# Weighted scatter of the second expert layer's tiles, and a last stage that reads plain arrays and adds on TensorE

**Trace summary.** How to read it: one execution, slowest core, us unless ns; L and a number is a source line. 1 busy time by engine, 2 the same in 40 slices (tenths; PEclk the granted TensorE clock), 3 DMA queues, 4 the chain that set the end, 5 groups by cost and what they waited for, 6 DMA issues and landing times. The chain is left out here.

```text
span 2582.9 us, 30746 instructions
## 1 busy us (share of the span) xinstructions
PE 2278.2 (88%) x10175; PEld 1646.3 (64%) x10176; DVE 1183.4 (46%) x1908; ACT 766.7 (30%) x1319; POOL 720.9 (28%) x603
## 2 busy tenths in 40 slices
PE   6995999898999999999999999999968763999980
PEld 4673344357877788988789898877744442666640
DVE  3233788667465443434543434444826543111114
ACT  4221566513222222222332222222233221222211
POOL 0002566544124411212221111212623433000006
PEclk8997999998999999999999999999988775999995
DMA  6537566241344544233353233345360312421216
GB/s 260 208 135 223 144 164 164 57 157 41 129 154 178 191 147 159 106 135 130 141 204 132 109 130 130 127 164 218 121 210 21 106 45 115 181 65 65 65 49 211
DMA packets 115839, 354.60 MB, mean 137 GB/s; under 512 B 9680, under 2 KB 10064, under 8 KB 99280
## 3 DMA queue, kind: packets, MB, share of 16 engines
q1 hardware_dynamic: 92320, 284.64, 32.5%
q0 software_dynamic: 16080, 54.28, 5.9%
q10 hardware_dynamic: 7360, 14.68, 1.5%
HBM read 236.43 MB, written 117.00 MB: 137 GB/s over the span
## 5 line engine op out<-in xcount | busy, mean ns | idle before, releaser
L1254 POOL TENSOR_TENSOR e_w_lo<-e_w_raw,e_w_hi 128x512 fp32r<-128x512 f32 x192 | 263.2, 1371 | 940.9 <-ACT e_w_hi L1471 940.8
L1315 PE MATMUL e_h<-e_x_hi,e_w_hi 128*128 128x512 f32 (+1 forms) x1024 | 365.4, 357 | 27.2 <-DVE e_w_lo L1582 15.1
L1316 PE MATMUL e_h<-e_x_lo,e_w_hi 128*128 128x512 f32 (+1 forms) x1024 | 363.3, 355 | 0.0
L1317 PE MATMUL e_h<-e_x_hi,e_w_lo 128*128 128x512 f32 (+1 forms) x1024 | 363.3, 355 | 0.0
L1592 DVE CAST e_g_hi<-e_g_raw 128x640 fp32r<-128x640 f32 (+1 forms) x192 | 96.5, 502 | 546.8 <-ACT e_g_raw L1463 546.0
L1354 PE MATMUL e_y<-e_w_hi,e_g_hi 128*128 128x512 f32 x832 | 330.0, 397 | 2.7 <-POOL e_w_lo L1254 2.5
L1355 PE MATMUL e_y<-e_w_lo,e_g_hi 128*128 128x512 f32 x832 | 324.8, 390 | 0.0
L1356 PE MATMUL e_y<-e_w_hi,e_g_lo 128*128 128x512 f32 x832 | 324.3, 390 | 0.0
L1463 ACT ACTIVATE e_g_raw<-e_h,e_b_sb 128x512 f32<-128x512 f32 (+1 forms) x256 | 156.1, 610 | 459.1 <-PE e_h L1317 446.0
L1315 PEld LDWEIGHTS e_h<-e_x_hi,e_w_hi 128*128 128x128 f32 x1024 | 195.7, 191 | 58.5 <-DVE e_w_lo L1582 13.0
L1471 ACT ACTIVATE e_w_hi<-e_w_raw 128x512 fp32r<-128x512 f32 x192 | 121.3, 632 | 372.7 <-PE e_y L1356 367.3
(11 more groups left out here) (295 smaller groups left out, 3172.1 us busy)
## 6 DMA issues: line engine op xcount, KB each, us to landing
e_w_raw<-in_w SPq DMA_DIRECT2D x96, 1024.0 KB, 6.9
dispatch<-e_bproj SPq DMA_DIRECT2D x8, 4096.0 KB, 18.0
qk_parts<-a_parts SPq DMA_DIRECT2D x16, 1024.0 KB, 4.3
a_stacks<-qk_parts SPq DMA_DIRECT2D x32, 512.0 KB, 8.4
wmod_sb<-in_wmod SPq DMA_DIRECT2D x12, 1024.0 KB, 8.5
e_wgu<-in_wgu SPq DMA_DIRECT2D x8, 1408.0 KB, 13.6
dispatch<-zero_rows POOLq DMA_DIRECT2D x10, 1024.0 KB, 10.4
ctx_t<-dispatch SPq DMA_DIRECT2D x8, 1280.0 KB, 7.0
```

The costliest lines, as they stand in the source:

```text
L1254: pool.tensor_tensor(w2l[:, c % 2, :], w2_raw[:, c // GROUP % 2, c % GROUP, :], w2h[:, c % 2, :].bitcast(F32), ALU.subtract).then_inc(w2_s ...
L1315: pe.matmul(out, wh[:, c, :], xh[:, c, rows], start=(c == 0), stop=False)
L1316: pe.matmul(out, wh[:, c, :], xl[:, c, rows], start=False, stop=False)
L1317: mm = pe.matmul(out, wl[:, c, :], xh[:, c, rows], start=False, stop=(c == KC - 1))
```

**Old kernel.**

| | us |
|---|---|
| time, median of 3 runs | 2593.36 (2593.17 to 2596.05) |
| profiled execution, its own time | 2584.52 |
| span of its profile | 2582.9 |
| TensorE busy | 2278.2 (88% of the span) |
| VectorE busy | 1183.4 (46%) |
| ScalarE busy | 766.7 (30%) |
| GpSimd busy | 720.9 (28%) |
| mean granted TensorE clock | 0.927 of full speed |

**Computes.**

```python
def _L1_ffn_ref(x, Wr, Wg, Wu, Wd):          # x: (4, 512, 512), 8 experts of inner width 352
    router_logits = jnp.einsum('bsh,he->bse', x, Wr)
    probs = jax.nn.softmax(router_logits.astype(jnp.float32), axis=-1)
    topk_w, topk_idx = jax.lax.top_k(probs, 2)
    topk_w = topk_w / jnp.sum(topk_w, axis=-1, keepdims=True)
    onehot = jax.nn.one_hot(topk_idx, E, dtype=topk_w.dtype)
    combine = jnp.einsum('bsk,bske->bse', topk_w, onehot)
    g = jnp.einsum('bsh,ehi->besi', x, Wg)
    u = jnp.einsum('bsh,ehi->besi', x, Wu)
    h = jax.nn.silu(g) * u
    y = jnp.einsum('besi,eih->besh', h, Wd)
    return jnp.einsum('bse,besh->bsh', combine.astype(x.dtype), y)
...
    h = _layernorm(x, axis=-1) * (1 + ca) + sa
    x = x + ga * _L1_attn_ref(h)
    h = _layernorm(x, axis=-1) * (1 + cb) + sb
    x = x + gb * _L1_ffn_ref(h, L1_ffn_Wr, L1_ffn_Wg, L1_ffn_Wu, L1_ffn_Wd)
    return x
```

**Patch.** Two new arrays in DRAM are added. `row_info` holds for each row of `dispatch1` its weight and the number of its place (c * 2048 + token), `results1` holds 2 x 2048 rows, one for each choice and token. At the start of attention and routing, SyncE fills `row_info` with a place that lies out of bounds, once GpSimd has made it. GpSimd scatters weight and place of each row into `row_info` by 32 more indirect DMAs, 8 bytes a row: those of the first three batches in the attention stage, behind the scatter of the rows, those of the last at the start of the experts' stage. The experts' stage loads 1 KB of `row_info` for each tile, ScalarE multiplies by the weight in the copy out of PSUM that it made before, and the store is an indirect DMA into `results1`, where rows that belong to no token are dropped. The last stage loads `results1` by eight plain DMAs of 1 MB on SyncE's queue, TensorE adds the two rows of a token by two float32 products with the identity, VectorE gates them out of PSUM and adds the residual, and the output is stored by two tiles instead of four. The gates are loaded on ScalarE's queue instead of SyncE's.

```diff
@@ -75,6 +75,9 @@
 
 
         self.dispatch1 = nc.dram_tensor("dispatch1", (E * T + SPARE * P, D), F32, kind="Internal").ap()
+
+        self.row_info = nc.dram_tensor("row_info", (E * T + SPARE * P, 2), F32, kind="Internal").ap()
+        self.results = nc.dram_tensor("results1", (2 * T, D), F32, kind="Internal").ap()
         self.qk_parts = nc.dram_tensor("qk_parts", (QUADS, B, 4, P, S), F32, kind="Internal").ap()
         self.v_rows = nc.dram_tensor("v_rows", (B, P, TB, D), F32, kind="Internal").ap()
 
@@ -951,6 +954,7 @@
         self.scatter_row = k.sb(f"{name}_scatter_row", [P, 2, NT], U32, stack=stack)
         assert T % P == 0
         self.gather_row = k.sb(f"{name}_gather_row", [P, 2, NT], U32, stack=stack)
+        self.info = k.sb(f"{name}_info", [P, 2, NT, 2], stack=stack)
 
 
 class Scatter:
@@ -1837,6 +1841,8 @@
         self.onehot, self.total, self.incl, self.rows_of = (
             sb(n, [P, E, 2, TB]) for n in ("onehot", "total", "incl", "rows_of"))
         self.row = sb("row", [P, 2, TB])
+        self.ids, self.nowhere = sb("ids", [P, 2, NT], I32), sb("nowhere", [P, 2 * (E * NT + SPARE)], I32)
+        self.ids_done, self.info_cleared = k.sem("rt1_ids_done"), k.sem("rt1_info_cleared")
         self.base = sb("base", [P, E])
         self.psum = k.ps("rt1_count_psum", [P, 2, E * self.PLACES], st)
         self.iota_done, self.consts = k.sem("rt1_iota_done"), k.sem("rt1_consts")
@@ -1844,6 +1850,7 @@
             k.sem(f"rt1_{n}") for n in ("exp_in", "exp_out", "onehot_done", "counted", "rows_done"))
         self.steps, self.step_done = 0, k.sem("rt1_step_done")
         self.scattered = [k.sem(f"rt1_scattered{i}") for i in range(2)]
+        self.info_scattered = k.sem("info_scattered")
 
     def step(self, dve, ins):
         self.steps += 1
@@ -1866,6 +1873,17 @@
         pool.memset(self.running[:, :, 0:1], 0.0).then_inc(self.consts, 1)
         pool.affine_select(out=self.earlier[:, :], in_=self.earlier[:, :], compare_op=ALU.is_gt, fill=0.0,
                            base=0, pattern=[[1, P]], channel_multiplier=-1).then_inc(self.consts, 1)
+
+
+        pool.iota(self.nowhere[:, :], [[0, 2 * (E * NT + SPARE)]], base=1 << 20, channel_multiplier=0).then_inc(self.ids_done, 1)
+        pool.iota(self.ids[:, :, :], [[T, 2], [P, NT]], base=0, channel_multiplier=1).then_inc(self.ids_done, 1)
+        pool.wait_ge(self.ids_done, 2)
+        pool.tensor_copy(self.routing.info[:, :, :, 1].bitcast(I32), self.ids[:, :, :]).then_inc(self.ids_done, 1)
+
+    def clear_info(self, eng):
+        eng.wait_ge(self.ids_done, 1)
+        eng.dma_start(self.k.row_info.rearrange("(p n) d -> p (n d)", p=P), self.nowhere[:, :].bitcast(F32)
+                      ).then_inc(self.info_cleared, 16)
 
     def begin(self, dve):
         dve.wait_ge(self.iota_done, 3)
@@ -1901,7 +1919,7 @@
         self.step(dve, dve.tensor_tensor(both, self.best[:, :, 0], self.best[:, :, 1], ALU.add))
         self.step(dve, dve.reciprocal(inv, both))
         for c in range(2):
-            self.step(dve, dve.tensor_tensor(self.routing.weight[:, c, b * TB:(b + 1) * TB], self.best[:, :, c], inv,
+            self.step(dve, dve.tensor_tensor(self.routing.info[:, c, b * TB:(b + 1) * TB, 0], self.best[:, :, c], inv,
                                              ALU.mult))
 
     def count(self, pe, b):
@@ -1948,6 +1966,19 @@
                     in_=norm.h_tile(b, i), in_offset=None, bounds_check=self.k.dispatch1.shape[0] - 1, oob_is_err=False,
                 ).then_inc(self.scattered[b % 2], 16)
 
+    def scatter_info(self, pool, b):
+        pool.wait_ge(self.ids_done, 3)
+        pool.wait_ge(self.info_cleared, 16)
+        for i in range(TB):
+            t = b * TB + i
+            for c in range(2):
+                pool.indirect_dma_start(
+                    out=self.k.row_info,
+                    out_offset=bass.IndirectOffsetOnAxis(ap=self.routing.gather_row[:, c, t:t + 1], axis=0),
+                    in_=self.routing.info[:, c, t, :], in_offset=None, bounds_check=self.k.row_info.shape[0] - 1,
+                    oob_is_err=False,
+                ).then_inc(self.info_scattered, 16)
+
     def wait_scattered(self, eng, b):
         eng.wait_ge(self.scattered[b % 2], 32 * TB * (b // 2 + 1))
 
@@ -2041,6 +2072,7 @@
                 norm2.load_gate(sp, 0)
                 norm2.load_mod(sp, 0)
                 router.load(sp)
+                route.clear_info(sp)
                 combine.load_shared(sp, EARLY)
                 norm1.load_gate(sp, EARLY)
                 weights.load_first(sp)
@@ -2071,7 +2103,9 @@
                     norm2.scale(pool, b)
                     if b > 0:
                         route.scatter(pool, b - 1, norm2)
+                        route.scatter_info(pool, b - 1)
                 route.scatter(pool, B - 1, norm2)
+                pool.wait_ge(route.info_scattered, 32 * TB * (B - 1))
                 for b in (B - 2, B - 1):
                     route.wait_scattered(pool, b)
 
@@ -2269,7 +2303,7 @@
             eng.dma_start(self.gate_up[:, rows, :], self.k.ins["wgu"][:, rows, :]).then_inc(self.others_loaded, 16)
 
 
-def experts1(k, weights, tile_expert):
+def experts1(k, routing, weights, tile_expert):
 
 
 
@@ -2286,6 +2320,7 @@
     x_in, x_out = [sem(f"x_loaded{i}") for i in range(2)], [sem(f"y_stored{i}") for i in range(2)]
     xt_full, xt_taken, g_full, u_full, silu_done, h_ready = (
         sem("xt_full"), sem("xt_taken"), sem("g_full"), sem("u_full"), sem("silu_done"), sem("h_ready"))
+    info_in, info_scattered = [sem(f"info_loaded{i}") for i in range(2)], k.sem("info_scattered")
     ht_full, ht_taken, y_full, y_taken = sem("ht_full"), sem("ht_taken"), sem("y_full"), sem("y_taken")
     with ExitStack() as st:
         def sb(n, shape, dtype=F32):
@@ -2297,6 +2332,7 @@
         h = sb("h", [P, 2, INNER])
         ht = sb("ht", [P, 2, NCH, P])
         y_sb = sb("y", [P, 2, D])
+        info = sb("info", [P, 2, 2])
         pt = k.ps("e1_xt_psum", [P, KC, P], st)
         pgu = k.ps("e1_gu_psum", [P, 4, D], st)
         ph = k.ps("e1_ht_psum", [P, 4, P], st)
@@ -2333,6 +2369,12 @@
                         sp.wait_ge(xt_full, 2 * q + p - 1)
                     sp.dma_start(x[:, p, :], rows(sp, k.dispatch1, q, p)).then_inc(x_in[p], 16)
 
+                def load_info(q, p, first=False):
+
+                    if not first:
+                        sp.wait_ge(x_out[p], 16 * q)
+                    sp.dma_start(info[:, p, :], rows(sp, k.row_info, q, p)).then_inc(info_in[p], 16)
+
                 load(0, 0, first=True)
                 load(0, 1, first=True)
 
@@ -2341,17 +2383,38 @@
                 weights.load_others(sp, range(weights.FIRST + 2, weights.FIRST + 4))
                 load(1, 1)
                 weights.load_others(sp, range(weights.FIRST + 4, E))
+                sp.wait_ge(info_scattered, 32 * NT)
+                load_info(0, 0, first=True)
+                load_info(0, 1, first=True)
                 with sp.Fori(2, LAST[0]) as q:
                     load(q, 0)
+                    load_info(q - 1, 0)
                     load(q, 1)
+                    load_info(q - 1, 1)
                 load(*LAST)
+                load_info(LAST[0] - 1, 0)
+                load_info(LAST[0] - 1, 1)
+                load_info(*LAST)
 
             @block.gpsimd
             def _(pool):
                 def store(q, p):
-                    pool.wait_ge(y_taken, 2 * q + p + 1)
-                    pool.dma_start(rows(pool, k.dispatch1, q, p), y_sb[:, p, :]).then_inc(x_out[p], 16)
-
+
+                    wait_alone(pool, y_taken, 2 * q + p + 1, k.passed)
+                    pool.indirect_dma_start(
+                        out=k.results, out_offset=bass.IndirectOffsetOnAxis(ap=info[:, p, 1:2].bitcast(U32), axis=0),
+                        in_=y_sb[:, p, :], in_offset=None, bounds_check=k.results.shape[0] - 1, oob_is_err=False,
+                    ).then_inc(x_out[p], 16)
+
+
+                for t in range(NT - TB, NT):
+                    for c in range(2):
+                        pool.indirect_dma_start(
+                            out=k.row_info,
+                            out_offset=bass.IndirectOffsetOnAxis(ap=routing.gather_row[:, c, t:t + 1], axis=0),
+                            in_=routing.info[:, c, t, :], in_offset=None, bounds_check=k.row_info.shape[0] - 1,
+                            oob_is_err=False,
+                        ).then_inc(info_scattered, 16)
                 with pool.Fori(0, LAST[0]) as q:
                     store(q, 0)
                     store(q, 1)
@@ -2439,7 +2502,8 @@
                 def take_y(q, p):
                     act.wait_ge(y_full, 2 * q + p + 1)
                     act.wait_ge(x_out[p], 16 * q)
-                    act.copy(y_sb[:, p, :], py[:, :]).then_inc(y_taken, 1)
+                    act.wait_ge(info_in[p], 16 * (q + 1))
```

(90 more changed lines are left out.)

**Predicted.** The prediction took GpSimd's 32 gathers to bound the last stage, and TensorE after the change. Its terms, -20 + 13 + 2.7 + 5.8 + 6 = +7.5 us, gave 2601 us, range 2587 to 2613.

**After the run.** The kernel needs nearly the same time, 0.44% more.

| | before | after |
|---|---|---|
| time, median of 9 runs, us | 2592.67 (2585.42 to 2596.29) | 2605.38 (2594.71 to 2606.44) |
| ratio, 95% interval | | 1.0044 (1.0028 to 1.0059) |
| profiled execution, its own time, us | 2584.52 | 2604.21 |
| span of its profile, us | 2582.9 | 2602.5 |
| mean granted TensorE clock | 0.927 | 0.931 |

The kernel is slower by 0.44%, which is 11 us of 2593. It is worked out from the starts of the same instructions in both traces.

A forecast was written before the change was run, and what follows sets the result against it.

The forecast's parts named there:

- Last stage, gathers of GpSimd replaced by plain loads and TensorE's sums: Last stage: TensorE instead of GpSimd's 32 gathers sets the pace, the end comes near 2563 instead of 2582.9, 20 us gained.
- the first load: Last stage: the first batch of the plain loads lands near 2527 us, in a stage that starts at 2517.3.
- one of GpSimd's gathers starts every 1.26 us: Last stage before the change: 32 gathers bind it, one starting every 1.26 us, the last at 2566.27.
- SyncE held back by GpSimd's table: Attention and routing: SyncE waits for the table before issuing shared rows and weights; modulation rows behind them come late, 13 us lost.
- the 2 us that TensorE had in hand: Attention and routing: modulation rows come some 14 us later, of which TensorE's slack takes 2 us.
- Eight scatters more for each batch on GpSimd: Attention and routing: 10.3 us more each batch; one delays gating by 2.7 us, another's delay the last row scatters by 5.8.
- The last scatters beside the weights: Experts' stage: the last eight information scatters meet seven experts' weight load, the first result waits, TensorE stalls about 6 us.

**Why the prediction was right, and which of its terms were not.**

The forecast was 2601 us, slower, with 20 us gained in the last stage and 27.5 us lost ahead of it. Measured were 2605.38 us against 2592.67, a ratio of 1.0044 (1.0028 to 1.0059). Its direction and its kind of reasoning held: a gain at the end, given back by new waits in stages ahead of it. That the number is so near is partly luck. The experts' stage lost 16 us more than forecast, while the traced stretches behind GpSimd's first scaling in the second layer sum to +26.7 us in one trace of the kernel after and to +19.8 in another, against +7.5 forecast and 12.7 between the medians. With one trace of the kernel before, of an execution 8 us under its median, that rest cannot be placed.

The main cause of the slower time is a term that the forecast put at 6 us. The eight indirect scatters that write 8 bytes for each row of the last batch run while the weights of seven experts are loaded, and the load falls from 424 to 111 GB/s for some 14 us. TensorE then waits 11.98 us for the third tile's rows and 6.16 us for the first result to be taken, and the experts' stage takes 342.0 us instead of 319.8. With those eight scatters left out, and the fourth batch's results with them, the stage took 328.1 us and the kernel's time was that of before (ratio 1.0002, 0.9986 to 1.0017). With rows of 64 bytes instead of 8, all scatters in place and the fill of the array moved later, the stage took 328.2 us, against 341.8 with the later fill alone. The changed kernel's own stage was 342.0 and 339.4 us in two traces, so 11 to 14 us of the 20 to 22 are the slowed load.

Point by point:

- Last stage, gathers of GpSimd replaced by plain loads and TensorE's sums, forecast -20 us: -17.8 us (65.6 to 47.8). TensorE's 64 instructions took 29.9 us, where 28 and some 3 for a start at half clock were forecast; the clock was granted at 0.50 of full speed in the 7 us before them, at 0.70 over the first 8 us and at 1.00 after. What was mis-sized is the first load: the first batch came 12.8 us into the stage and not 9.7. The trace has 136 GB/s in its row from 2554 to 2560 us (the loads' issue begins at 2554.66) and 394 in the next. The reading that one of GpSimd's gathers starts every 1.26 us leaves out two that took 5.2 us each; the start of the last, 2566.27, was right, and the sum does not suffer.
- SyncE held back by GpSimd's table, so that the second batch's modulation rows come late, forecast +13 us: +8.9 us. The mechanism was right. With the fill issued later, the time from GpSimd's first scaling to its second, which needs these rows, went back from 47.3 to 38.3 us, and the kernel's time fell by 8.4 us. The size was not: the second scaling came 10 us later than before, and not 14. The forecast's own 14 us less the 2 us that TensorE had in hand are also 12 and not 13, which would have made the total +6.5.
- Eight scatters more for each batch on GpSimd, forecast +2.7 and +5.8 us: +3.4 us up to the last routing (+1.1 in a second trace), and +6.0 us to the last batch's row scatters (23.7 us behind the last routing instead of 17.7). These held. Not forecast was that the barrier behind them comes later too: from the last row scatter's issue to the experts' first product there are 15.0 us instead of 11.1. In four other traces there are 13.1 to 13.6, with rows of 64 bytes and with the last eight scatters left out too. What makes up these 2 to 4 us stays open.
- The last scatters beside the weights, forecast +6 us: +22.1 us. This is the term that was wrong. The forecast took GpSimd's gathers beside a weight load, which landed in 22.1 us, as the price of the small scatters: it saw that they would be late and took the load itself to run on at its old rate. The part that it had, the first result waiting for its information (17.4 us of ScalarE's time, 6.16 of TensorE's), was right in kind and size: with the last scatters left out TensorE still waits 5.1 us there, and 4.1 us went when, with the scatters issued ahead of the weights, the first information was loaded ahead of them too. The part at nothing was the load's own slowing, 11 to 14 us. About 3 us of the stage are explained by neither.

Moving the eight scatters ahead of the weights did not bring the time back (ratio 1.0056): the stage fell to 327.7 us, but the stretch ahead grew by 18.1 us, of which 10.3 are the issue of eight more instructions of GpSimd; the last of them took 10.4 us to land, which fits the rest.

On small packets the Trainium skill, in "DMA: Bandwidth & Descriptors", section "Why small descriptors are slow (HBM only)", states a fixed overhead of about three cycles for each packet and 32 bytes of metadata for each operation. That rule is about the small transfer's own efficiency; from its figures, with beats of 32 bytes, an estimate is 4 cycles for 8 bytes and 5 for 64, so both would cost much the same. The runs differ from that: beside the weights the scatters of 64 bytes landed in a median of 5.5 us and those of 8 bytes in 10.4 to 11.1 us, and 64 bytes left the load beside them at 320 GB/s while the scatters were issued and 428 after, where 8 bytes took it to between 111 and 185. The measurement decides.

**What to carry to other kernels.**

When a stage's work is spread into stages ahead of it, price what the new small transfers do to the large ones beside them, and not only their own landing: rows that show GB/s falling while the DMA share stays high (here 111 GB/s at 0.92) are the sign. Where scattered records are of 8 bytes, try padding them to 64 before anything is reordered; here that, with 8 bytes still read back, gave the stage 13.6 us back and the kernel 7 to 12. And before an instruction that waits is put into a queue of loads, look at what lies behind it in that queue: here one fill of 0.14 MB, waiting for a table of GpSimd, held back the issue of 7 MB of weights and of the modulation rows by 20 us.

**What the runs showed of the hardware.**

- Eight indirect scatters of 128 rows of 8 bytes (8 KB in all) beside 10 MB of weight loads: 111 to 148 GB/s over the 14 to 16 us behind their issue in three traces, at a DMA share of 0.92 to 0.95; with 64 bytes a row 428 GB/s over the same stretch. Whether fewer bytes than 64, or 8 bytes further apart, would do was not run.
- With hardly any other traffic such scatters are slow too: eight at a time, behind eight of 2 KB rows, they landed in medians of 4.2 to 6.9 us in three traces, and with 64 bytes a row in 2.1 to 2.2. The last of 32 scatters of GpSimd in a row (eight of 2 KB rows, eight of 8 bytes, and both again) took 10.4 us. Scatters of 2 KB rows took a median of 2.8 us in the kernel before.
- A float32 sum by two products with the identity cost 1.87 us a tile of 128 x 512 on TensorE (29.9 us for 16), the first of them below full clock.
